# Two-layer graph attention: the work between the layers rearranged, four clip masks made by GpSimd, key tiles folded in twos, value bias folded into the output bias

## The edit

- The bias of the values in layer 0 is no longer added by a matmul in front of each projection of the values. It is multiplied by the output weights once (`project_value_bias`) and goes into the row that is added to the input. The output weights of layer 0 come with the second load.
- GpSimd makes the clip masks of pairs 8 to 11, VectorE still those of pairs 12 to 15.
- For blocks 1 to 3 GpSimd adds the two halves of the scaled contexts (`fold`) before the output projection; the projection then has half as many terms, other than for the last pair, which isn't folded but is scaled in two halves, from a bank of its own.
- The second statistics of block 0, which stood between the clips of pair 14 and 15, stand behind the last clip. The steps of the norms of blocks 1 to 3 are interleaved, and GpSimd normalises block 1.
- The queries of the first tile (128 of 512) are projected and taken alone; the others, the value projections and the second halves of the queries go behind them or behind the first scores. VectorE takes the last tile of the transposed input and of the keys, instead of ScalarE. Three bias masks stand ahead of the first `mask_max`, as before, in other places.

The diff, without the host's packing, the semaphores' names and the names of tiles and banks:

```diff
--- before.py
+++ after.py
+POOL_MASKS = 12
...
+LAST_MIX0 = 4
...
-    + [("V0.0", 6, "act"), ("K0.1", 7, "act"), ("V0.1", 6, "act"), ("Q0.1", 7, "act")]
-    + [("O0.0", 0, "dve"), ("O0.1", 0, "norm"), ("O0.2", 2, "norm"), ("T1.0", 1, "act"), ("O0.3", 5, "norm")]
-    + [("K1x.0", 3, "act"), ("Q1x.0", 4, "dve"), ("Q1y.0", 1, "dve"), ("T1.a", 6, "act"), ("V1.0", 0, "dve")]
-    + [("T1.b", 2, "act"), ("K1y.a", 7, "act"), ("K1y.b", 3, "act"), ("V1.1", 6, "dve")]
-    + [(name, TURNS[n % 3], taker(name)) for n, name in enumerate(IN_TURN[:-4])] + [("R2", MIX1, "act")]
+    + [("BO", 5, "act"), ("V0.0", 6, "act"), ("K0.1", 7, "act"), ("V0.1", 6, "act"), ("Q0.1", 7, "act")]
+    + [("O0.0", 0, "dve"), ("O0.1", 0, "norm"), ("O0.2", 2, "norm"), ("O0.3", 5, "norm"), ("T1.0", 1, "act")]
+    + [("K1x.0", 3, "act"), ("Q1x.h", 4, "dve"), ("Q1y.h", 1, "dve"), ("T1.a", 6, "act"), ("T1.b", 7, "dve")]
+    + [("Q1x.r", 5, "dve"), ("K1y.a", 0, "act"), ("K1y.b", 2, "dve"), ("Q1y.r", 7, "dve")]
+    + [("V1.0", 6, "dve"), (IN_TURN[0], TURNS[0], "act"), ("V1.1", 6, "dve")]
+    + [(name, TURNS[n % 3], taker(name)) for n, name in enumerate(IN_TURN[:-4]) if n] + [("R2", MIX1, "act")]
...
-                    if w == "V0":
-                        pe.matmul(bank_of(name), ones[0:1, :], v0_row[0:1, None, :].to_broadcast([1, HT, P]),
-                                  start=True, stop=False, skip_group_check=True)
                     for t in range(last - first):
                         mm = pe.matmul(bank_of(name)[:, t * P:(t + 1) * P], x_all[:, t * P:(t + 1) * P], w_t[w],
-                                       start=w != "V0", stop=True, skip_group_check=w == "V0")
+                                       start=True, stop=True)
                 else:
                     mm = pe.matmul(bank_of(name)[:, 0:(last - first) * P], w_t[w], x_all, start=True, stop=True)
                 mm.then_inc(filled, 1)
+            def project_value_bias():
+                pe.matmul(bank_of("BO")[:, 0:P], b_col["V0"].to_broadcast([P, P]), w_t["O0"], start=True, stop=True)\
+                  .then_inc(filled, 1)
...
+                elif p < PAIRS - 1:
+                    pe.wait_ge(l0_scaled, p)
                 else:
-                    pe.wait_ge(l0_scaled, p)
+                    pe.wait_ge(l0_clipped, UNITS)
                 block, kt, count = pair_of(p)
                 cols = (BLOCKS[block][1] - BLOCKS[block][0]) * P
                 for i in range(count):
                     for h in range(HEADS):
                         at = (h % 2) * HALF + i * cols
-                        mm = pe.matmul(bank[HD * h:HD * (h + 1), MIX0, i * cols:(i + 1) * cols],
+                        mm = pe.matmul(bank[HD * h:HD * (h + 1), MIX0 if p < PAIRS - 1 else LAST_MIX0, i * cols:(i + 1) * cols],
...
-                terms = HT if layer == 0 else last - first
+                terms = context.shape[1] // P
...
+            project_value_bias()
             project("V0.0")
-            pe.wait_ge(taken["act"], taken_by("K0.r"))
+            pe.wait_ge(taken["act"], taken_by("BO"))
...
-            for p in range(14):
+            pe.wait_ge(consts_made, 4)
+            for p in range(13):
                 sums(p)
                 mix0(p)
...
+            sums(13)
             pe.wait_ge(l0_clipped, 30)
             pe.wait_ge(inputs_biased, 2)
             open_sum(0, 1)
-            pe.wait_ge(l0_added, added_by(11))
-            context_terms(0, 1, ctx_t[:, 1, :], True)
+            pe.wait_ge(l0_folded, 1)
+            context_terms(0, 1, ctx_t[:, 1, 0:2 * P], True)
+            mix0(13)
+            sums(14)
             mix0(14)
             sums(15)
-            pe.wait_ge(l0_clipped, 31)
+            mix0(15)
+            pe.wait_ge(l0_clipped, UNITS)
             open_sum(0, 2)
-            pe.wait_ge(l0_added, added_by(13))
-            context_terms(0, 2, parts[:, 0, :], True)
-            mix0(15)
+            pe.wait_ge(l0_folded, 2)
+            context_terms(0, 2, parts[:, 0, 0:2 * P], True)
+            open_sum(0, 3)
+            pe.wait_ge(l0_folded, 3)
+            context_terms(0, 3, parts[:, 2, 0:2 * P], False)
+            for half in range(2):
+                pe.wait_ge(l0_scaled, PAIRS + half)
+                context_terms(0, 3, parts[:, 3, 2 * half * P:2 * (half + 1) * P], half == 1)
             pe.wait_ge(x1_made[0], 1)
             turn_x1("0")
-            pe.wait_ge(l0_clipped, UNITS)
-            open_sum(0, 3)
-            context_terms(0, 3, parts[:, 2, :], False)
-            pe.wait_ge(l0_scaled, PAIRS)
-            context_terms(0, 3, parts[:, 3, :], True)
             pe.wait_ge(taken["act"], taken_by("T1.0"))
+            pe.wait_ge(c_loaded, DMA)
             project("K1x.0")
-            project("Q1x.0")
-            pe.wait_ge(taken["act"], taken_by("T1.0"))
-            project("Q1y.0")
+            project("Q1x.h")
+            project("Q1y.h")
             pe.wait_ge(l0_logged, PAIRS)
             pe.wait_ge(x1_made[1], 1)
             pe.wait_ge(x1_made[2], 1)
             turn_x1("a")
-            pe.wait_ge(centred, 2)
-            project("V1.0")
-            pe.wait_ge(centred, 3)
             pe.wait_ge(x1_made[3], 1)
             turn_x1("b")
+            pe.wait_ge(centred, 4)
+            project("Q1x.r")
             pe.wait_ge(taken["act"], taken_by("T1.a"))
             project("K1y.a")
-            pe.wait_ge(taken["act"], taken_by("T1.b"))
+            pe.wait_ge(centred, 3)
+            pe.wait_ge(taken["dve"], taken_by("T1.b"))
             project("K1y.b")
-            pe.wait_ge(taken["dve"], taken_by("V1.0"))
-            pe.wait_ge(taken["act"], taken_by("K1y.b"))
+            project("Q1y.r")
+            pe.wait_ge(taken["act"], taken_by("K1y.a"))
+            pe.wait_ge(taken["dve"], taken_by("K1y.b"))
             for g in range(PAIRS):
                 if g:
                     pe.wait_ge(l1_masked, 2 * g)
+                if g == 2:
+                    pe.wait_ge(taken["dve"], taken_by("Q1y.r"))
                 if g == T:
                     pe.wait_ge(taken["act"], taken_by("Q1y.1"))
                 score1(g)
                 if g == 0:
+                    project("V1.0")
+                    wait_bank("Q1x.1")
+                    project("Q1x.1")
+                    continue
+                if g == 1:
+                    pe.wait_ge(taken["dve"], taken_by("V1.0"))
                     project("V1.1")
-                    for name in ("Q1x.1", "Q1y.1"):
-                        wait_bank(name)
-                        project(name)
-                    continue
+                if g == 2:
+                    wait_bank("Q1y.1")
+                    project("Q1y.1")
...
+            def take_turned_x1(end):
+                name = f"T1.{end}"
+                first, last = TOKENS[end]
+                dve.wait_ge(filled, filled_by(name))
+                dve.tensor_copy(x_t1[:, first * P:last * P], bank_of(name)[:, 0:(last - first) * P]).then_inc(taken["dve"], 1)
+            def take_keys(name, target):
+                first, last = TOKENS[name[-1]]
+                dve.wait_ge(filled, filled_by(name))
+                dve.tensor_scalar(target, bank_of(name)[:, 0:(last - first) * P], b_col[name.split(".")[0]], None, ALU.add)\
...
+                    if T <= u // 2 < POOL_MASKS:
+                        dve.wait_ge(late_made, u // 2 - T + 1)
+                    else:
+                        dve.wait_ge(clip_made, (1, 2, 3, 3, 4, 4, 5, 5)[kt] if block == 0 else u // 2 - POOL_MASKS + 6)
...
-                dve.tensor_tensor(target, bank[:, MIX0, :], norm_row[:, p % 2, :], ALU.mult).then_inc(l0_scaled, 1)
+                if p < PAIRS - 1:
+                    dve.tensor_tensor(target, bank[:, MIX0, :], norm_row[:, p % 2, :], ALU.mult).then_inc(l0_scaled, 1)
+                    return
+                for half in range(2):
+                    cols = slice(2 * half * P, 2 * (half + 1) * P)
+                    dve.tensor_tensor(target[:, cols], bank[:, LAST_MIX0, cols], norm_row[:, p % 2, cols], ALU.mult)\
+                       .then_inc(l0_scaled, 1)
...
-            for p in range(PAIRS):
+            for p in range(13):
                 if p in (0, 2):
                     make_clip_mask(p + 4, 2)
-                if T <= p + 4 < PAIRS:
+                if POOL_MASKS <= p + 4 < PAIRS:
                     make_late_mask(p + 4)
                 scale_pair(p)
                 for u in (2 * p + 6, 2 * p + 7):
...
                     add_residual(0, 0)
                     take_stats(0, 0, 0, tiles_of(0, 0))
                     take_moments(0, 0, 0)
-                if p == 11:
-                    take_stats(0, 0, 1, tiles_of(0, 0))
-                    take_moments(0, 0, 1)
-                if p == 13:
-                    make_bias_mask(0)
-                    take_stats(0, 1, 0, tiles_of(0, 1))
-                    take_moments(0, 1, 0)
-                    centre(1)
```

(187 more changed lines are left out.)

## What the kernel has to compute

```python
# x: (8, 1024, 128); adj: (1024, 1024), sparse and symmetric, ones on the diagonal; 4 heads of 32
def layer0(x, adj):                       # per head
    s = clip(q @ k.T / sqrt(32), -10, 10)
    s = where(adj == 0, -10, s)
    out = (softmax(s) @ v) @ Wo.T + bo + x        # q, k, v = x @ W.T + b
    return layernorm(out) * gamma + beta
def layer1(x, adj):
    s = where(adj == 0, -inf, q @ k.T / sqrt(32))
    return (softmax(s) @ v) @ wo.T + bo
x = layernorm(x + layer0(x, adj))
x = layernorm(x + layer1(x, adj))
```

## Baseline

| | |
|---|---|
| time before, median of 3 | 156.35 us (156.3 to 156.55) |
| the profiled execution: its own time, and the span of its slowest core | 156.62 us, span 154.8 us |
| spans of the eight cores | 153.3 to 154.8 us |
| busy, share of the span: TensorE, its weight loads, VectorE, ScalarE, GpSimd | 94%, 55%, 85%, 78%, 25% |

### Profiler output for the unedited kernel

The page is one execution under the profiler, slowest core; times in us unless marked ns, Lnnn a source line. Parts: engine busy times, 40 slices in busy tenths (PEclk is TensorE's granted clock), DMA queues, the critical chain, the costliest instruction groups (busy, mean ns, idle before and its releaser), DMA issues. The chain is left out here.

```text
span 154.8 us, 4193 instructions; the slowest of 8 cores (153.3 to 154.8 us)
## 1 busy us (share of the span) xinstructions
PE 145.1 (94%) x1690; PEld 84.9 (55%) x1690; DVE 131.7 (85%) x252; ACT 120.0 (78%) x204; POOL 38.2 (25%) x43
## 2 busy tenths in 40 slices
PE   6999999999998897999879999999999999999990
PEld 2644222232353444777444557766766668767980
DVE  0176699999999999877868998989899989999764
ACT  3258799999988999944629998888888985888922
POOL 5140004577390895630200000000011000141100
PEclk9999999999999999999999999999999999999998
DMA  4939965559993000000000000000000000002002
GB/s 146 154 46 134 157 108 137 206 57 130 139 169 61 0 4 0 4 4 0 0 0 2 0 4 0 0 6 0 4 0 4 0 0 4 2 4 70 4 0 68
DMA packets 5747, 7.08 MB, mean 46 GB/s; under 512 B 224, under 2 KB 4320, under 8 KB 5728
## 3 DMA queue, kind: packets, MB, share of 16 engines
q0 software_dynamic: 3168, 4.19, 20.4%
q1 hardware_dynamic: 2560, 2.63, 5.3%
HBM read 10.49 MB, written 0.52 MB: 71 GB/s over the span
## 5 line engine op out<-in xcount | busy, mean ns | idle before, releaser
L698 DVE CUSTOM_DVE_ANT_0 stage<-bank,bias_mask 128x1024 f32<-128x1024 f32 x32 | 37.9, 1221 | 5.2 <-issue 4.1
L876 ACT ACTIVATE stage<-stage,row_max 128x1024 f32<-128x1024 f32 x32 | 36.3, 1140 | 2.7 <-DVE row_max L698 2.7
L855 ACT ACTIVATE ring<-stage 128x1024 f32<-128x1024 f32 x32 | 32.4, 1046 | 2.4 <-DVE stage L611 1.9
L401 PEld LDWEIGHTS bank<-ident,stage 128*128 128x128 f32 x256 | 27.5, 140 | 11.7 <-ACT stage L876 9.7
L401 PE MATMUL bank<-ident,stage 128*128 128x128 f32 x256 | 32.9, 278 | 0.5 <-DVE y L635 0.2
L886 ACT ACTIVATE ring<-bank 128x512 f32<-128x512 f32 x32 | 19.1, 597 | 8.6 <-PE bank L401 8.6
L611 DVE SCALAR_TENSOR_TENSOR stage<-bank,clip_mask 128x1024 f32<-128x1024 f32 x16 | 18.8, 1218 | 2.9 <-issue 1.6
L708 DVE COPY ring<-bank 128x512 f32<-128x512 f32 x32 | 20.6, 684 | 0.2 <-PE bank L401 0.2
L986 POOL TENSOR_TENSOR ctx_t<-ctx_t,scaled 128x512 f32<-128x512 f32 x10 | 12.8, 1281 | 26.3 <-DVE scaled L628 26.3
L382 PE MATMUL bank<-k1x_t,q1x_t 32*128 32x512 f32 x64 | 18.0, 639 | 1.3 <-ACT k1y_t L834 0.8
L299 PE MATMUL bank<-q_t,k_t 32*128 32x128 f32 (+2 forms) x256 | 18.4, 401 | 0.7 <-DVE stage L611 0.3
(11 more groups left out here) (91 smaller groups left out, 161.2 us busy)
## 6 DMA issues: line engine op xcount, KB each, us to landing
bias_mask<-adj POOLq DMA_DIRECT2D x1, 2048.0 KB, 18.1
clip_mask<-adj_t POOLq DMA_DIRECT2D x1, 1024.0 KB, 13.5
c_in<-pack_c SPq DMA_DIRECT2D x1, 768.0 KB, 7.4
clip_mask<-adj_t POOLq DMA_DIRECT2D x1, 512.0 KB, 8.2
x_tok<-x SPq DMA_DIRECT2D x1, 512.0 KB, 6.0
a_in<-pack_a SPq DMA_DIRECT2D x1, 387.0 KB, 3.1
b_in<-pack_b SPq DMA_DIRECT2D x1, 384.0 KB, 6.5
clip_mask<-adj_t POOLq DMA_DIRECT2D x2, 128.0 KB, 6.6
```

Source lines behind the costliest of these rows:

```text
L401: mm = pe.transpose(bank_of(name)[:, t * P:(t + 1) * P], stage[:, u % STAGE, (HT * c + t) * P:(HT * c + t + 1) * P], ident[:, :])
L698: dve.tensor_tensor_reduce(out=stage[:, u % STAGE, :], in0=bank[:, 2 * (u % 2):2 * (u % 2) + 2, :].rearrange("p h n -> p (h n)"), in1=bias ...
L855: act.activation(ring[:, u % RING0, :], stage[:, u % STAGE, :], ACT.Exp, scale=EXP_SCALE0).then_inc(l0_exped, 1)
L876: act.activation(stage[:, u % STAGE, :], stage[:, u % STAGE, :], ACT.Exp, bias=row_max[:, u:u + 1], scale=-1.0, accum_out=row_sum[:, u:u + ...
```

## Timing with the edit

Faster: a run takes 1.6% less time than it did.

The changed kernel takes 153.9 us (median; the kernel before beside it 156.3 us): the ratio is 0.984, 95% interval 0.9828 to 0.9853. In some executions of several of these kernels the cores of a die run at a lower granted clock (down to 0.82) and take up to 19 us longer, so times are of executions without that, and where the profiled one had it, stages are read from a core of the other die. The change makes the kernel 2.4 us faster, where 4.0 us had been forecast; the time lies inside the stated range of 150.4 to 154.8 us. The gain is clear of its interval but small, 1.6%: with a band of 2% around the old time for "the same", it falls into that band, for which the prediction had a chance of 0.03. The profiled execution took 153.88 us with a span of 152.1 us on its slowest core, core 0; the core medians of the two dies fell from 154.2 and 153.7 us to 151.4 and 151.5 us.

What follows compares the result with a forecast made beforehand. Bounds: VectorE in layer 0, with TensorE and ScalarE nearly full, a chain of small steps between the layers, then TensorE. Gains 1.4 + 0.9 + 2.2 = 4.5 us, less 0.5, about 4.0, gave 152.4 us, range 150.4 to 154.8.

Steps and rivals of the forecast that it cites:

- the same: Whole kernel: the outcome of no change in time, given a chance of 0.03, beside faster 0.9 and slower 0.07.
- The start: Layer 0, before VectorE's clip at 16.24 us: removing two bias matmuls from TensorE gains 1.4 us, mostly VectorE's 1.56 us wait.
- The four masks given to GpSimd: Layer 0: four of eight masks, 1.9 us, leave VectorE; nearly full ScalarE and TensorE cap the gain at 0.9 us.
- Between the layers: Last clip to layer 1's first scores: statistics leave the clips, projections lose half their terms, the chain shortens; 2.2 us net.
- The first groups of layer 1: Start of layer 1: values' and queries' work that now falls among these groups costs 0.5 us.
- TensorE is full behind that: From layer 1's first scores, at 78.33 us: TensorE's work stays unchanged, so whatever they gain should reach the end.
- fear GpSimd there: GpSimd's folds, norms and masks hold up transposes, layer 1's first groups return the rest: 157.2 us; slower had chance 0.07.

## Looking back

### Why the prediction had the direction and missed the size

The main cause of the gain: in layer 0 two bias matmuls left TensorE's start, and four masks left VectorE. With these two parts alone, and everything between the layers as before, the kernel took 153.9 us, as with the whole change, against 156.3 us for the kernel before. All that was rearranged between the layers is worth 0.1 us in the sum of the stages: it wins 1.15 us up to the first mask of layer 1 and loses 1.03 us up to the ninth.

The prediction summed four terms to 4.0 us; 2.4 us came. One core's stages, counted from its first clip, give 2.60 us: the start 0.2 us more than forecast, the masks as forecast, the stage between the layers 1.05 us less, the first groups of layer 1 0.5 us worse.

- **The start, forecast at 1.4 us.** The prediction said that the second bias matmul stood ahead of the scores for which VectorE idled 1.56 us. Right: from the first clip to the first scaled pair VectorE takes 9.01 us instead of 10.60 us, 1.59 us less. But it is not a term by itself. With the bias folded alone the kernel was only 1.1 us faster, because 0.54 us were lost again where VectorE's masks now met GpSimd's instructions at another moment (one mask took 1.27 us instead of 0.73 us).
- **The four masks given to GpSimd, forecast at 0.9 us.** Between the fifth and the ninth scaled pair 0.86 us were gained, as forecast. Beside the folded bias alone it is 1.40 us, since the masks that leave VectorE are then the ones that meet GpSimd.
- **Between the layers, forecast at 2.2 us net.** This is the step that failed, by its size. From the ninth scaled pair to the first mask of layer 1 the profile shows 33.45 us instead of 34.60 us: 1.15 us. Block 0's second statistics, moved behind the last clip, are 0.75 us of it (put back between the clips, that much later came the first mask, on a core at full clock). The prediction saw that VectorE was 2.11 us busy of 4 between 68 and 72 us, and took the rest as free to hold more. With the work interleaved it was busy for 3.69 us of these 4, and for 14.24 us of the 15.97 us from the last clip to the first mask (before: 11.59 us of 15.94 us): VectorE had become what bounds the stage. Part of that is standing still. GpSimd had been given the norm of block 1 and did its bias additions for layer 1 there, and beside it some of VectorE's instructions that touch only SBUF didn't end until GpSimd's had. One bias mask took 0.96 us, and 0.42 us once the additions were held back; that change alone made the kernel 0.5 us faster, 153.4 us. Without these two additions in its way the term would have been near 1.7 us, still under 2.2 us; two instructions that stood still beside GpSimd's norms (1.41 us instead of 0.60 us) are part of what is left, by how much wasn't measured. The prediction did fear GpSimd there, but for another reason, that GpSimd itself would be late and hold up the transposes. In the profile the transposes wait 1.30 us for VectorE's normalisation, not for GpSimd's. That VectorE would stand still was no term of the sum.
- **The first groups of layer 1, forecast as a loss of 0.5 us.** The loss is 1.03 us, twice that: 16.54 us instead of 15.51 us from the first to the ninth mask. Before, all projections left over stood in group 0, in which TensorE otherwise waits for VectorE (0.66 us in the changed kernel). The change set one value projection into group 1 and one query projection into group 2, ahead of the transposes, and the copies of both value projections among the masks. With that query projection moved back to group 0 the stage took 16.04 us and the kernel 0.5 us less, 153.4 us. What makes the other 0.53 us is not shown: the value projection on TensorE or its copy, with which VectorE has no idle time from the third to the fifth mask.
- **TensorE is full behind that, so whatever the first scores gain reaches the end.** Half right. The first mask of layer 1 came 3.63 us earlier after the first clip, and 1.03 us of that was gone by the ninth mask. But from the ninth mask to the end of the span the kernel before, the changed one and the one with the two layer-0 parts alone take 59.65, 59.65 and 59.64 us, so what was gained by then was kept.

On the stretched instructions the Trainium skill, page "SBUF — State Buffer", section "Who interferes with whom", states that VectorE in its two-port modes and GpSimd contend for a shared pair of ports, which the first to come holds for its whole instruction while the other waits. The trace agrees: GpSimd's addition ran from 71.37 to 72.64 us, VectorE's mask began at 71.96 us and ended at 72.92 us, 0.28 us after it, while VectorE's copies and clips that read PSUM beside GpSimd kept their length (1.21 us for a clip).

What stays open: with the bias matmuls back in the changed kernel the time was 158.6 us, 2 us more than the 2.5 us of its stages explain. Beside the profiled execution, which took 156.32 us, one to three cores had a mean clock of 0.978 in each (spans of 156.3 to 156.9 us; at 1.000 it was 153.3 to 154.5 us, and once 157.1 us). The changed kernel's cores kept 0.994 or more. With GpSimd's additions held back one core had 0.987 once, and that execution took 156.5 us. In the profile with the bias matmuls back the clock does fall between the layers (0.50 from 72 to 74 us on core 3), but that cost the core 0.14 us. So where the 2 us go, and why that kernel is hit and the changed one isn't, was not settled.

### What to carry to other kernels

Split a span into stages, each from one event that every version has to the next, and count from the first one that isn't a load: seven numbers then told which part of this wide change worked, where the total of 2.4 us told nothing. Check a theory on them by building the kernel with one part alone. An idle stretch of an engine is free only until it is filled; ask what bounds the stage once it is, and on which of GpSimd's instructions VectorE's would wait there. Leave left-over work in the group that waits anyway: here one projection of 1.13 us, moved back there, gave 0.5 us.

### What the runs showed of the hardware that was not expected

- The same mask of 128x512 bf16 takes GpSimd 1.93 us and VectorE 0.28 us, seven times less; the move paid since GpSimd had time to spare (busy for 25% of the span before). The Trainium skill, page "GPSIMD Engine Reference", section "Engine selection", has one-input elementwise work on GpSimd at roughly line rate; here GpSimd needs 3.8 ns for each of the 512 columns (1.93 us / 512) and VectorE 0.55 ns (0.28 us / 512), and the measurement decides.
- A VectorE mask of 128x512 in layer 0 took between 0.26 and 1.27 us, by the moment at which it met an instruction of GpSimd (1.29 us long in the longest case). So a shift of 1.6 us at the start changed the cost of work 18 us later, by 0.54 us.
- TensorE's clock fell to 0.50 between the layers on some cores of two of the kernels (the bias matmuls back; the statistics back between the clips) and on others not, with the same program and the same wait. With the bias matmuls back TensorE stood still for 1.77 us on core 3 and on core 0; behind it six matmuls took 2.92 us on core 3, where the clock had fallen, and 1.57 us on core 0. The changed kernel has the same wait of 1.77 us on core 3, and kept 1.00.
- Those 1.35 us of slower matmuls cost the stage 0.14 us, since TensorE would otherwise have waited for VectorE (1.64 us on core 0, 0.30 us on core 3). With the statistics back between the clips the four cores whose clock fell took 0.2 to 0.45 us longer for that stage.
